# One more 128x512 16-bit product per tile in the convolution stage of a two-layer graph network

## The diff under test

The stage gets a buffer `filler` of 128x512 16-bit values, which POOL fills with ones before its first gather. PE waits for that once. After each tile's score it runs one product of the buffer's first 128 columns with all 512, into bank 7, whose content nobody reads. Nothing else differs.

```diff
--- before.py
+++ after.py
@@ -1352,14 +1352,16 @@
         gate = sb("gate", [P, KD, 16])
         gate_bias = sb("gate_bias", [1, 16])
         z = sb("z", [P, NT, D])
+        filler = sb("filler", [P, 512], BF16)
         scores = Scores(c, "conv0", sb, z, gate, 16, gate_bias)
         norm = RowNorm(c, sb, "conv0")
         arrived = c.sems("conv0", *(f"arrived{j}" for j in range(SLOT)))
-        w_in, added, z_saved = c.sems("conv0", "w_in", "added", "z_saved")
+        w_in, added, z_saved, filled = c.sems("conv0", "w_in", "added", "z_saved", "filled")
         block = own.enter_context(c.nc.Block())
 
         @block.gpsimd
         def _(pool):
+            pool.memset(filler[:, :], 1.0).then_inc(filled, 1)
             for t in range(NT):
                 fetch_node(c, pool, t, agg, added, arrived)
 
@@ -1375,12 +1377,14 @@
         @block.tensor
         def _(pe):
             pe.wait_ge(w_in, 2 * 16)
+            pe.wait_ge(filled, 1)
             for t in range(NT):
                 if t % J == 0:
                     scores.flip(pe, t)
                 if t % J + 1 < J:
                     scores.flip(pe, t + 1)
                 scores.score(pe, t)
+                pe.matmul(c.bank[7][:, :], filler[:, 0:P], filler[:, :], start=True, stop=True)
 
         @block.scalar
         def _(act):
```

## What the kernel has to compute

```python
# 3125 nodes (25 tiles of 128), 256 features, 53125 edges with the loops
xn = _layernorm(x)
x = x + _L0_gnn_ref(xn, src, dst, weight, bias) + _L0_mix_ref(xn[None], ...)[0]
# _L0_ffn_ref(_layernorm(x)):
gate_logits = x @ gate_w + gate_b          # 16 experts
topk_vals, topk_idx = jax.lax.top_k(gate_logits, 2)
...
```

## Where the time went without the edit

| | |
|---|---|
| median of 3 runs | 3318.49 us |
| profiled execution, its own time | 3317.98 us |
| its span in the profile | 3316.3 us |
| mean granted PE clock over the span | 0.643 |
| PE busy | 1541.7 us (46%) |
| DVE busy | 1464.9 us (44%) |
| POOL busy | 1996.8 us (60%) |
| score products of this stage, `L1334`, PE | 100 records, 23.5 us |
| transposes of this stage, `L270` on `conv_z`, PE | 50 records, 15.9 us |
| bias products of this stage, `L1337`, PE | 50 records, 15.1 us |

### Profiler output for the unedited kernel

One profiled execution on the slowest core, in us unless ns is written; L12 is line 12 of the kernel. 1 busy time (PEld: TensorE's weight loads), 2 busy tenths in 40 slices (PEclk: granted clock), 3 DMA queues, 4 the chain that ended last, 5 costly groups with the idle time before them and its releaser, 6 DMA issues. The chain is left out here.

```text
span 3316.3 us, 32991 instructions
## 1 busy us (share of the span) xinstructions
PE 1541.7 (46%) x6342; PEld 1067.8 (32%) x6342; DVE 1464.9 (44%) x3679; ACT 493.3 (15%) x1312; POOL 1996.8 (60%) x2108
## 2 busy tenths in 40 slices
PE   5448775549984653366666400002471000053771
PEld 4225554439972321233343200002330000043660
DVE  4556675452215255555533443443544444346223
ACT  2002211213322211011121100001220000023220
POOL 1777777415541177777757777775377777630661
PEclk8767887559995577556565555556655555565895
DMA  5666666425444266666645666664366666620436
GB/s 196 231 229 213 220 202 211 129 86 170 142 147 149 89 224 221 214 216 218 213 151 190 211 212 208 208 207 141 117 206 207 206 207 212 206 65 24 132 122 214
DMA packets 241727, 594.26 MB, mean 179 GB/s; under 512 B 55526, under 2 KB 130052, under 8 KB 241668
## 3 DMA queue, kind: packets, MB, share of 16 engines
q0 software_dynamic: 97856, 265.95, 27.5%
q1 hardware_dynamic: 143812, 327.68, 26.6%
HBM read 329.31 MB, written 264.15 MB: 179 GB/s over the span
## 5 line engine op out<-in xcount | busy, mean ns | idle before, releaser
L692 DVE SCALAR_TENSOR_TENSOR walk_state<-walk_state,walk_mark,walk_ring 128x256 f32<-128x256 f32 x1664 | 805.6, 484 | 970.2 <-DMA walk_ring<-a,walk_idx 602.3
L665 POOL DMA_INDIRECT walk_ring<-a,walk_idx x832 | 794.9, 955 | 306.1 <-issue 181.0
L665 POOL DMA_INDIRECT walk_ring<-support,walk_idx x416 | 406.8, 978 | 188.9 <-issue 93.6
L665 POOL DMA_INDIRECT walk_ring<-h,walk_idx x416 | 405.5, 975 | 185.8 <-issue 92.3
L745 PE MATMUL bank<-ident,walk_state 128*128 128x128 f32 x8 | 2.8, 448 | 790.7 <-DVE walk_state L692 790.7
L745 PEld LDWEIGHTS bank<-ident,walk_state 128*128 128x128 f32 x8 | 1.1, 203 | 793.2 <-DVE walk_state L692 792.5
L1768 PE MATMUL bank<-experts_cols,experts_up_w 128*128 128x128 f32 x1496 | 196.9, 284 | 18.1 <-SPq L1733 10.2
L1768 PEld LDWEIGHTS bank<-experts_cols,experts_up_w 128*128 128x128 f32 x1496 | 185.8, 200 | 20.3 <-issue 20.0
L1785 PE MATMUL bank<-experts_down_w,experts_hidden 128*128 128x256 f32 x736 | 183.9, 388 | 0.3 <-issue 0.3
L1826 DVE TENSOR_TENSOR experts_result<-bank,experts_down_b 128x256 f32<-128x256 f32 x120 | 50.9, 424 | 290.8 <-PE bank L1785 290.8
L1710 POOL DMA_INDIRECT expert_out<-experts_result,experts_idx x120 | 118.1, 985 | 91.4 <-DVE experts_result L1826 66.4
(11 more groups left out here) (390 smaller groups left out, 2689.8 us busy)
## 6 DMA issues: line engine op xcount, KB each, us to landing
state<-walk_state SPq DMA_DIRECT2D x128, 896.0 KB
state<-walk_state SPq DMA_DIRECT2D x128, 768.0 KB
walk_ring<-a,walk_idx POOLq DMA_INDIRECT x832
walk_mix_cols<-z_cols SPq DMA_DIRECT2D x20, 640.0 KB, 6.4
finish_y_in<-expert_out SPq DMA_DIRECT2D x20, 640.0 KB
experts_up_w<-in_L_ffn_w SPq DMA_DIRECT2D x22, 512.0 KB, 9.4
experts_down_w<-in_L_ffn_w SPq DMA_DIRECT2D x22, 512.0 KB, 5.8
walk_ring<-support,walk_idx POOLq DMA_INDIRECT x416
```

The costliest lines, as they stand in the source:

```text
L665: pool.indirect_dma_start(ring[:, j, :], None, table[:, :], bass.IndirectOffsetOnAxis(idx[:, h, j:j + 1], 0)).then_inc(arrived[j], 16)
L692: vec.scalar_tensor_tensor(out=state[:, j, :], in0=state[:, (j - 1) % RING, :], scalar=mark[:, h, j:j + 1], in1=ring[:, j, :], op0=join, o ...
```

## A guess before measuring

The prediction took PE's serial chain to bound the convolution stage: 10.6 us for the products, plus about 0.5 for the memset, less about 0.5 for PE's waits, makes 10.6 us on 3318.5, so 3329 us (3316 to 3333).

## Timing with the edit

The kernel needs nearly the same time, 0.2% more.

The changed kernel takes 3321.24 us (median of 20 runs, 3317.25 to 3324.58); the kernel before, run beside it, 3315.18 us (20 runs, 3306.21 to 3321.3). The ratio is 1.002, with a 95% interval of 1.0013 to 1.0027, or 4.3 to 9.0 us more. The forecast was slower, at 3329 us (3316 to 3333): the direction is right, the size too large. The time itself lies inside the range.

The account below looks back on a forecast made before the run.

Parts of the forecast that it names:

- PE sets the stage: Convolution stage, 661 to 671 us: PE sets the pace, busy 9.96 of 10 us, while DVE and ACT have room.
- The clock stays at 1.2 GHz: Convolution stage: PE's granted clock stays at 0.50 with the filler, so the products add serial time; slower by over 0.2% 0.73.
- The alternative of a full clock: Convolution stage: denser work brings 2.4 GHz, 10 to 13 us gained, time near 3306 us; faster by over 0.2% 0.20.
- the later finish stage: Evidence from a later stage: PE stayed at 0.50 through 10 us of fully busy work, over half in 256-column 32-bit products.
- The price of a product: PE's chain in the convolution stage: 0.44 us for each of the 24 products that delay a next tile, 10.6 us.
- The cancelling: Around each product on PE: its exposed weight load and the next tile's load, hidden under it, were taken to cancel.
- The fill on POOL: Start of the convolution stage: the memset ahead of POOL's first gather adds about 0.5 us.
- PE's waits in the first group: First group of tiles: PE waits there, which takes about 0.5 us off the added time.
- The starting point: Whole kernel before the change: the forecast counted its added time from 3318.5 us.

## Review

### Why the forecast had the right sign and too large a size

**The main cause.** The convolution stage's time is PE's serial chain at 1.2 GHz, and the added product lengthens it: with the fill and the wait kept but the 25 products taken out the stage takes 61.73 us, with them 69.51. The whole kernel's 6.1 us between medians (4.3 to 9.0 by its interval) holds these 7.8 us.

**PE sets the stage: right.** The forecast took PE for the engine that sets the pace. PE is busy 9.96 of 10 us before and after. Taking its 25 bias products off it shortened the stage from 61.7 to 47.8 us and the kernel by 14 us (ratio 0.9962).

**The clock stays at 1.2 GHz: right, and the crux.** The granted clock is 0.50 in every window of the changed stage, as before. The alternative of a full clock and a time near 3306 us was put at 0.20. It isn't fanciful: with four products a tile, one execution had its clock rise in mid-stage, and a tile went from 3.45 to 1.86 us. With two a tile it didn't rise in the profiled execution; with 52 products ahead of the stage it was full at the start, and then one a tile lost it before the second group while two a tile kept it in the profiled execution (stage 51.67 us). A single product in a tile of 2.17 us neither brings the clock nor holds it. The forecast leaned on the later finish stage, which stays at 0.50 through 10 us of fully busy work; that was the right row. The Trainium skill, TensorE: Matmul & The Clock Gate, Part 1, says that the gate follows how busy PE has been recently. By that rule, read as busy time, a stage with PE 99.6% busy would be at the full clock; this case's rows show it at 0.50, so a busy PE in the profile is no sign of the full clock.

**The price of a product: the step that failed.** The forecast took 24 x 0.44 = 10.6 us for the products, and let the new product's own weight load (taken as exposed) cancel the load that the long product would hide. The products cost 7.8 us. The size of the columns was right: a second product per tile cost 0.427 us each, 10.24 us. The cancelling was wrong. The new load adds nothing: from the bias product to whatever follows it is 0.54 us with and without the change. What the product hides does come off: the next transposes' weight load starts 0.01 us behind the product, PE goes on to them after 0.40 us, and from there to the score it is 0.42 us instead of 0.48, so that a tile grows by 0.35 us. On the last tile of a group of five, which has no transposes in front of its score, it is more: from score to bias it took 0.96 us and takes 0.81, and the product adds 0.25 us. A group grows by 1.63 us where five times 0.427 would be 2.13, and over the stage that is the 2.4 us between 10.24 and 7.8. Products with 128 columns tell the same: 25 of them cost 0.64 us, where the columns alone would be 2.6. That it is the hidden loads that shorten what follows is read from this overlap in the traces; no run took the loads apart from the rest. The Trainium skill, the same page, Part 1, says that PE's queue can pull a weight load ahead of matmuls in flight; the loads recorded under the product agree.

**The fill on POOL: wrong, 0.5 us.** The forecast added about 0.5 us for the fill ahead of POOL's first gather. It takes 0.52 us, but the first gather starts 0.76 us behind the load's issue, against 0.73: POOL had that time. With fill and wait but no products the stage is 61.73 us, as before.

**PE's waits in the first group: nothing to see.** The forecast took off 0.5 us for waits into which the products might fall. PE still waits 0.43 us for ACT's first copy there, as before. Two wrong terms cancelled, by luck.

**The starting point: 3.3 us.** The forecast counted from 3318.5 us, the median of three runs; 20 runs of the same kernel give 3315.2. Of the 7.8 us between forecast and time, 3.3 are this, 2.8 the price above (10.6 against 7.8), and 1.7 the difference between stage and whole, which is within the scatter. The forecast of 10.6 us more lies above the interval's upper end of 9.0, so the size is off by more than noise.

**What stays open.** The kernels that reach the full clock in the stage and keep adding two or four products a tile scatter by 22 to 38 us, while two a tile with nothing ahead, whose profile stays at 0.50, scattered by 2.6. In all four of them the slowest run has a mean clock at or near the lowest (0.639 to 0.646) and the fastest one near the highest (0.647 to 0.652). So the scatter goes with how much of the kernel ran at the full clock; where a slow run lost it, and why, isn't shown, since only one execution of each has a trace. Nor is it shown why the change's cost in the medians is 1.7 us under that of the stage.

**The version that beats both** leaves the filler out and takes the bias off PE: 3299.97 us, 0.9962 of the kernel before (0.9949 to 0.9975). With the filler it was 5.8 us slower. With 40 products ahead and two per tile it was no faster in the median (3300.48 us) and scattered by 22 us.

### What to carry to other kernels

Busy PE at half clock is not a call for more PE work: price the filler first as serial time, columns at the lower clock less the weight loads that it hides (here 0.33 us a product instead of 0.43), and weigh that against a gain that comes only if the clock does rise. Look for a stage of the same kernel that is fully busy and still at half clock. Taking 25 tiny products off the chain gave 14 us where fillers gave none for sure: two records of such a product have weight loads of 0.50 us, four of the score 0.98, so a single row costs as much to load as 128.

### What the runs showed of the hardware

- The granted clock depends on what came before: in the profiled executions two wide products per tile left it at 0.50 through the whole stage, and kept it at 1.00 when 52 products had raised it first.
- A stage with PE busy 5.00 of 5 us lost the full clock within its first group, with transposes of 128 columns and products of 16 on PE and no 512-column product between them.
- At 1.2 GHz a 128-column 16-bit product with its own weight load, between a 16-column bias product and what follows it, cost 0.027 us; one with 512 columns 0.33; a second of 512 behind it 0.427 (0.64, 7.8 and 10.24 us over the stage, each by the 24 that delay a next tile).
